# Graph attention with a feed-forward part: partial head outputs summed in place after the next maxima, and attention weights transposed pair by pair

## The chip, the cores and the metric

The kernel runs on one core of a Trainium2 chip. The metric is device time in microseconds (us) of one execution, the median of several runs. A core has five engines that run side by side and wait for one another through semaphores: PE (TensorE, matrix products; its weight loads are told apart as PEld), DVE (VectorE), ACT (ScalarE), POOL (GpSimd) and SP (SyncE, which issues DMAs here). Products and transposes of PE land in PSUM. DVE and ACT read it.

## The reference

Cut to what is computed (all in float32, 32 batches of 256 rows by 512 features, 8 heads of 64):

```python
pe = relu(layernorm(x))
edge = attn(lin(pe, q1), lin(pe, k1), lin(pe, v1), mask=adj.transpose)
edge = ln(edge + pe) * g1 + b1
upd  = attn(lin(pe, q2), lin(edge, k2), lin(edge, v2), mask=adj)
node = ln(pe + upd) * g2 + b2
out  = x + ln(node + lin(gelu(lin(node, w1)), w2)) * g3 + b3
# attn: softmax(q k^T / 8, masked) v, each head on its own
```

## The kernel before, in words

Every product is made in three, from operands split in a high and a low part, so that PE's fast format keeps float32's precision. The program has two stages, one after the other: attention (all 32 batches, two attentions each) and the feed-forward part (16 passes of 512 rows). The change touches the first stage and its hand-over to the second.

The first stage is a chain of 64 *halves*: one attention of one batch each. A first half (`h.att == 1`) computes edge features, a second half (`h.att == 2`) the node update of another batch, in turns. A half treats its 8 heads in two *quads* (`q` 0 and 1) of four heads, that is two *pairs* each (`p = 2q` and `2q + 1`). So there are 128 quads, and the same four come again and again: second half q 0, second half q 1, first half q 0, first half q 1. They are called quads A, B, C and D below. The order on each engine is written out by hand in `half(h)`. In one quad:

- PE makes the scores of both pairs (L922, into four banks `quad_ps`), then pieces of projections for a later half (L853 to L855), then the **transposes** of the attention weights (`transpose_probs`, L940), mixed with the transposes of two finished head pairs (`transpose_heads_halves`, L350), more projections, and the products of weights and values (`weigh_values`, L960 and L961) of either pair, which land in `heads_ps`.
- DVE makes the maxima of the four heads with their masks (L1210), later the low parts of the transposed weights (L1216), the rows of finished heads (L362), the low parts of projections (L1194, L1199), and in quads of some kinds moments of a layer norm (L380 to L386) and 32 by 32 block transposes (`turn_blocks`, L1247).
- ACT makes the exponentials (L1072), the high parts of the transposed weights (L1080) and of projections (L1061, L1065).

A weight tile has 128 partitions, and its transposes run as two streams on the two halves of PE's rows. Two halves must not write the same bank at the same time. So each pair is transposed in two steps, `own = 0` and `own = 1`, in which the halves write crossed banks, and step 1 waits for the semaphore `s_first_rows` (`probs_first_rows_transposed`) that the last transpose of step 0 raises. Heads do the same with `s_first_heads`.

`weigh_values` leaves each pair's output in `heads_ps` in two parts that have to be added, the one on the other 64 partitions. `heads_across` (ACT, L316) copies the part that lies across into `heads_part`, and `heads_sum` (DVE, L326) adds it to the part in place, into `heads_t`. There is one `heads_part`, so ACT's copy of a pair waits until DVE's sum of the pair before is done. Before the change, the sum of pair `2q` is DVE's last step of quad `q`, ahead of the next quad's maxima, and that of pair `2q + 1` follows those maxima:

```python
for u in range(q * QUAD, (q + 1) * QUAD):
    maxima(h, u)
ended = h if q else h.before
if ended is not None:
    late.heads_sum(dve, ended, (2 * q - 1) % PAIRS)
    inverse_sums(ended, (q - 1) % QUADS)
```

Of the kernel before, what the change touches and what calls it, by code (L numbers as in the profile page):

```python
# [8 lines left out]
ALU = mybir.AluOpType  # L9
# [3 lines left out]
P = 128  # L13
# [218 lines left out]
def at_least(engine, semaphore, value):  # L232

    if isinstance(value, int) and value <= 0:
        return
    engine.wait_ge(semaphore, value)


class Rows:
# [3 lines left out]
    def __init__(self, nc, ctx):  # L243
        def sb(name, shape, dt=F32):
            return ctx.enter_context(nc.sbuf_tensor(name, shape, dt))
# [30 lines left out]
        self.heads_part, self.heads_t = sb("heads_part", [P, N]), [sb(f"heads_t{i}", [P, N]) for i in range(2)]  # L276
# [31 lines left out]
    def heads_across(self, act, h, p):  # L308


        pair = h.pos * PAIRS + p
        act.wait_ge(self.s_pv, h.head0 + 2 * p + 2)
        at_least(act, self.s_heads_t, pair)
        for a in range(2):
            own, other = slice(a * HD, (a + 1) * HD), slice((1 - a) * HD, (2 - a) * HD)
            last = act.activation(self.heads_part[own, :], self.heads_ps[p % 2][other, a * N:(a + 1) * N], ACT.Copy)  # L316
        last.then_inc(self.s_heads_part, 1)

    def heads_sum(self, dve, h, p):

        pair = h.pos * PAIRS + p
        dve.wait_ge(self.s_heads_part, pair + 1)
        at_least(dve, self.s_rows_ps, pair - 1)
        for a in range(2):
            own = slice(a * HD, (a + 1) * HD)
            last = dve.tensor_tensor(self.heads_t[p % 2][own, :], self.heads_ps[p % 2][own, a * N:(a + 1) * N],  # L326
                                     self.heads_part[own, :], ALU.add)
        last.then_inc(self.s_heads_t, 1)
# [98 lines left out]
def attention_part(nc, x, adj, adj_t, w, columns, bv1_row, bv2_row, peeled_rows, node_rows, ff_columns, feed, late):  # L427


    with ExitStack() as ctx:  # L430
# [417 lines left out]
        def _(pe_eng):  # L848
# [77 lines left out]
            def transpose_probs(h, q, own):  # L926

                for p in (2 * q, 2 * q + 1):  # L930
                    if own:
                        pe_eng.wait_ge(s_first_rows, h.pos * PAIRS + p + 1)
                    else:
                        pe_eng.wait_ge(s_exp, h.head0 + 2 * p + 2)
                    for j in range(NT):
                        for t in range(NT):
                            for a in range(2):
                                u, half_rows = (2 * p + (a ^ own)) % QUAD, slice(a * HD, (a + 1) * HD)
                                first = j * N + t * P + a * HD
                                last = tr(quad_ps[u][:, first:first + HD],  # L940
                                          probs[half_rows, u, t, j * P:(j + 1) * P], ident[half_rows, half_rows])
                    if own:
                        last.then_inc(s_probs_t, 2)
                    else:
                        last.then_inc(s_first_rows, 1)
# [67 lines left out]
            def half(h):  # L1013
                for q in range(QUADS):
# [12 lines left out]
                    for own in range(2):  # L1027
                        transpose_probs(h, q, own)
                        if q or h.before is not None:
                            late.transpose_heads_halves(pe_eng, h if q else h.before, (2 * q - 2) % PAIRS, own)  # L1030
# [146 lines left out]
        def _(dve):  # L1177
# [144 lines left out]
            def half(h):  # L1322
                for q in range(QUADS):
# [6 lines left out]
                    if ended is not None:  # L1330
                        late.heads_sum(dve, ended, (2 * q - 1) % PAIRS)
                        inverse_sums(ended, (q - 1) % QUADS)
# [21 lines left out]
                    late.heads_sum(dve, h, 2 * q)  # L1354
# [17 lines left out]
def feed_forward_part(nc, x, node_rows, feed, late, row_vectors, out):  # L1372

    with ExitStack() as ctx:  # L1374
# [290 lines left out]
        def _(dve):  # L1665
# [11 lines left out]
            def setup():  # L1677
                late.heads_sum(dve, last_rows, PAIRS - 1)
# [169 lines left out]
```

## Time and profile before

| | |
|---|---|
| median of 3 runs | 3310.95 us (3308.97 to 3313.49) |
| the profiled execution: time | 3302.87 us |
| its span, first to last instruction | 3301.1 us |
| granted clock of PE, mean | 0.992 |
| PE busy | 3214.6 us, 97% |
| PE weight loads busy | 2821.5 us, 85% |
| DVE busy | 2266.7 us, 69% |
| ACT busy | 1507.4 us, 46% |
| POOL busy | 1486.1 us, 45% |

A row of the timeline gives the start from the span's start, the time from the start of its first instruction to the end of its last, engine, line, operation, tiles, form and the number of instructions merged, and in brackets the idle time of the engine before it and what ended it. Matmuls are pipelined: the next starts before the one ahead of it has ended, so PE's time is read from start to start. A wait in brackets counts only from the end of the record ahead, and is less than the delay of the start. A group row gives the busy time, the mean duration in ns, and the idle time just before its instructions.

### The profile page before, as it was taken

Reading aid. Unit: us, or ns where it says so; the run is one execution under the profiler, and the core shown is the slowest. Engines: PE = TensorE matmul, PEld = TensorE weight load, DVE = VectorE, ACT = ScalarE, POOL = GpSimd, SP = SyncE. Lnnn points to the kernel's source line nnn. Section 1 sums busy time; section 2 is a strip of 40 time slices with the busy share of each in tenths; the row PEclk is TensorE's granted clock in tenths of the full one; section 3 lists DMA queues with packets and bytes.
Section 4 is the critical chain, followed back from the end, with each engine's and each line's share of the span. In section 5 each row is a group of like instructions: output and inputs, shape, how many; then the busy total and the mean of one; then the engine's idle time right before and its main releaser. Section 6 shows DMA issues by size and latency. Waiting matters only on the chain. (4 is left out here: it accounts for less than half of the span.)

```text
span 3301.1 us, 66534 instructions
## 1 busy us (share of the span) xinstructions
PE 3214.6 (97%) x24140; PEld 2821.5 (85%) x24140; DVE 2266.7 (69%) x5751; ACT 1507.4 (46%) x4141; POOL 1486.1 (45%) x1130
## 2 busy tenths in 40 slices
PE   7999999999999999999999799999999999999998
PEld 7898988989999889888999688888888888888886
DVE  6788888888888888888888754444444444444444
ACT  5666666676766666666766621111111111111111
POOL 1455555565555555565555333333333333333334
PEclk9999999999999999999999899999999999999999
DMA  3222223223323223223322241111111111111110
GB/s 123 60 73 75 75 75 81 71 75 80 76 72 77 69 74 81 72 75 79 77 72 69 77 141 51 52 52 51 51 51 51 51 40 35 40 46 41 51 52 26
DMA packets 521809, 217.82 MB, mean 66 GB/s; under 512 B 385472, under 2 KB 465344, under 8 KB 521536
## 3 DMA queue, kind: packets, MB, share of 16 engines
q1 hardware_dynamic: 521536, 214.24, 24.3%
q8 instruction: 164, 2.69, 0.3%
q14 instruction: 109, 0.89, 0.1%
HBM read 148.14 MB, written 66.06 MB: 65 GB/s over the span
## 5 line engine op out<-in xcount | busy, mean ns | idle before, releaser
L853 PE MATMUL proj_ps<-matrices 128*128 128x256 f32 (+1 forms) x2560 | 808.1, 316 | 8.5 <-DVE matrices L1184 4.1
L854 PE MATMUL proj_ps<-matrices 128*128 128x256 f32 (+1 forms) x2560 | 781.0, 305 | 0.0
L855 PE MATMUL proj_ps<-matrices 128*128 128x256 f32 (+1 forms) x2560 | 779.5, 304 | 0.0
L1650 ACT ACTIVATE hid<-hid_ps,b_c 128x512 f32<-128x512 f32 x256 | 176.6, 690 | 1157.7 <-PE hid_ps L1593 1157.7
L1691 DVE CAST hid_hi<-hid 128x512 fp32r<-128x512 f32 x256 | 156.3, 611 | 713.6 <-ACT hid L1650 713.6
L853 PEld LDWEIGHTS proj_ps<-matrices 128*128 128x128 f32 x2560 | 488.4, 191 | 51.2 <-issue 10.0
L1072 ACT ACTIVATE probs<-quad_ps,neg_max 128x256 f32<-128x256 f32 x1024 | 468.6, 484 | 87.2 <-DVE neg_max L1210 78.2
L855 PEld LDWEIGHTS proj_ps<-matrices 128*128 128x128 f32 x2560 | 489.2, 191 | 21.6
L854 PEld LDWEIGHTS proj_ps<-matrices 128*128 128x128 f32 x2560 | 489.4, 191 | 15.7
L1210 DVE CUSTOM_DVE_ANT_0 quad_ps<-quad_ps,mask 128x256 f32<-128x256 f32 x1024 | 402.0, 458 | 12.7 <-PE quad_ps L922 9.0
L1591 PE MATMUL hid_ps<-z_t_hi,matrices 128*128 128x512 f32 x1024 | 399.6, 390 | 3.2 <-PEq L430 2.6
L1593 PE MATMUL hid_ps<-z_t_hi,matrices 128*128 128x512 f32 x1024 | 399.3, 390 | 0.0
L1592 PE MATMUL hid_ps<-z_t_lo,matrices 128*128 128x512 f32 x1024 | 399.3, 390 | 0.0
L1608 PE MATMUL out_ps<-matrices,hid_hi 128*128 128x512 f32 x1024 | 398.4, 389 | 0.0
L1609 PE MATMUL out_ps<-matrices,hid_hi 128*128 128x512 f32 x1024 | 398.4, 389 | 0.0
L1610 PE MATMUL out_ps<-matrices,hid_lo 128*128 128x512 f32 x1024 | 398.4, 389 | 0.0
L1540 POOL TENSOR_TENSOR rstd<-var,neg_half 128x4 f32<-128x4 f32 x15 | 15.3, 1018 | 748.9 <-DVE var L1707 748.9
L1216 DVE TENSOR_TENSOR probs_t_lo<-quad_ps,probs_t_hi 128x512 fp32r<-128x512 f32 x512 | 338.5, 682 | 18.8 <-ACT probs_t_hi L1080 18.5
L316 ACT ACTIVATE heads_part<-heads_ps 64x256 f32<-64x256 f32 x512 | 193.6, 378 | 281.0 <-DVE heads_t L326 188.6
L1080 ACT ACTIVATE probs_t_hi<-quad_ps 128x512 fp32r<-128x512 f32 x512 | 264.6, 604 | 43.1 <-PE quad_ps L940 43.0
L397 POOL TENSOR_SCALAR rows<-rows,row_mv,row_rstd 128x512 f32<-128x512 f32 x128 | 265.5, 2083 | 6.7
L1693 DVE TENSOR_TENSOR hid_lo<-hid,hid_hi 128x512 fp32r<-128x512 f32 x256 | 254.0, 992 | 8.8
(139 smaller groups left out, 6553.8 us busy)
## 6 DMA issues: line engine op xcount, KB each, us to landing
pe<-x SPq DMA_DIRECT2D x32, 512.0 KB, 3.6
pe_rows<-pe SPq DMA_DIRECT2D x32, 512.0 KB, 2.8
pe_again<-pe_rows SPq DMA_DIRECT2D x32, 512.0 KB, 4.0
node_rows<-rows SPq DMA_DIRECT2D x64, 256.0 KB, 2.9
z_blocks<-node_rows SPq DMA_DIRECT2D x64, 256.0 KB, 4.2
z<-node_rows SPq DMA_DIRECT2D x16, 1024.0 KB, 6.8
xr<-x SPq DMA_DIRECT2D x16, 1024.0 KB, 8.5
out<-xr SPq DMA_DIRECT2D x64, 256.0 KB, 2.0
```

Of the source, the lines that this page charges most:

```text
L853: mm(out, stat_hi, mov_hi, start=first, stop=False)
L854: mm(out, stat_hi, mov_lo, start=False, stop=False)
L855: return mm(out, stat_lo, mov_hi, start=False, stop=last)
L1072: last = act.activation(probs[:, u % QUAD, t, :], quad_ps[u % QUAD][:, t * N:(t + 1) * N], ACT.Exp, bias=neg_max[:, u % QUAD, t:t + 1], sc ...
L1210: last = dve.tensor_tensor_reduce(s, s, mask[h.slot][:, t, :], -SCALE, 3e38, ALU.add, ALU.min, neg_max[:, u % QUAD, t:t + 1])
L1216: dve.tensor_tensor(probs_t_lo[:, u % QUAD, :, :].rearrange("p t n -> p (t n)"), quad_ps[u % QUAD][:, :], probs_t_hi[:, u % QUAD, :, :].re ...
L1591: mm(o, feed.w1(0, d, f), z_t_hi[:, d, :], start=d == 0, stop=False)
L1592: mm(o, feed.w1(0, d, f), z_t_lo[:, d, :], start=False, stop=False)
L1593: last = mm(o, feed.w1(1, d, f), z_t_hi[:, d, :], start=False, stop=d == DC - 1)
L1608: mm(o, hid_hi[f % 2][:, s], feed.w2(0, f), start=f == 0, stop=False)
L1609: mm(o, hid_hi[f % 2][:, s], feed.w2(1, f), start=False, stop=False)
L1610: last = mm(o, hid_lo[f % 2][:, s], feed.w2(0, f), start=False, stop=f == FT - 1)
```

## The change

Four things change.

- `heads_part` is gone. ACT's copy (`heads_across`) writes into `heads_t[p % 2]`, and DVE's sum reads and writes that tile. ACT's copy now waits until PE has transposed the pair two before (`s_rows_ps`), which DVE's sum waited for until now, and no longer for the sum of the pair before.
- DVE's sum of pair `2q` moves from the end of quad `q` to behind the next quad's maxima, directly ahead of that of pair `2q + 1`. That of the very last half moves over the border into the feed-forward stage's `setup`.
- `transpose_probs` handles one pair at a time.
- PE's order in the transpose stretch becomes: step 0 of pair `2q`, step 0 of the heads, step 1 of pair `2q`, step 0 of pair `2q + 1`, step 1 of the heads, step 1 of pair `2q + 1`.

```diff
-        self.heads_part, self.heads_t = sb("heads_part", [P, N]), [sb(f"heads_t{i}", [P, N]) for i in range(2)]
+        self.heads_t = [sb(f"heads_t{i}", [P, N]) for i in range(2)]
...
         act.wait_ge(self.s_pv, h.head0 + 2 * p + 2)
-        at_least(act, self.s_heads_t, pair)
+        at_least(act, self.s_rows_ps, pair - 1)
...
-            last = act.activation(self.heads_part[own, :], self.heads_ps[p % 2][other, a * N:(a + 1) * N], ACT.Copy)
+            last = act.activation(self.heads_t[p % 2][own, :], self.heads_ps[p % 2][other, a * N:(a + 1) * N], ACT.Copy)
...
         dve.wait_ge(self.s_heads_part, pair + 1)
-        at_least(dve, self.s_rows_ps, pair - 1)
...
-                                     self.heads_part[own, :], ALU.add)
+                                     self.heads_t[p % 2][own, :], ALU.add)
...
-                    for own in range(2):
-                        transpose_probs(h, q, own)
-                        if q or h.before is not None:
-                            late.transpose_heads_halves(pe_eng, h if q else h.before, (2 * q - 2) % PAIRS, own)
+
+                    ended = h if q else h.before
+                    transpose_probs(h, 2 * q, 0)
+                    if ended is not None:
+                        late.transpose_heads_halves(pe_eng, ended, (2 * q - 2) % PAIRS, 0)
+                    transpose_probs(h, 2 * q, 1)
+                    transpose_probs(h, 2 * q + 1, 0)
+                    if ended is not None:
+                        late.transpose_heads_halves(pe_eng, ended, (2 * q - 2) % PAIRS, 1)
+                    transpose_probs(h, 2 * q + 1, 1)
...
                     if ended is not None:
+                        late.heads_sum(dve, ended, (2 * q - 2) % PAIRS)
                         late.heads_sum(dve, ended, (2 * q - 1) % PAIRS)
...
                     side_splits(h, q, 2)
-                    late.heads_sum(dve, h, 2 * q)
...
             def setup():
+                late.heads_sum(dve, last_rows, PAIRS - 2)
                 late.heads_sum(dve, last_rows, PAIRS - 1)
```

The transpose stretch of one quad on PE, with what each group waits for (L940 are weights, L350 heads; `exp_ready` is ACT's, `heads_t_ready` DVE's, the other two are PE's own). Before:

```order
6045 L855 MATMUL proj_ps<-matrices 128x256
6046 L940 MATMUL quad_ps<-ident,probs 128x64 [waits exp_ready]
6047 L940 MATMUL quad_ps<-ident,probs 128x64 x7
6048 L940 MATMUL quad_ps<-ident,probs 128x64 [waits exp_ready]
6049 L940 MATMUL quad_ps<-ident,probs 128x64 x7
6050 L350 MATMUL heads_ps<-ident,heads_t 128x64 [waits heads_t_ready]
6051 L350 MATMUL heads_ps<-ident,heads_t 128x64 x3
6052 L940 MATMUL quad_ps<-ident,probs 128x64 [waits probs_first_rows_transposed]
6053 L940 MATMUL quad_ps<-ident,probs 128x64 x7
6054 L940 MATMUL quad_ps<-ident,probs 128x64 [waits probs_first_rows_transposed]
6055 L940 MATMUL quad_ps<-ident,probs 128x64 x7
6056 L350 MATMUL heads_ps<-ident,heads_t 128x64 [waits first_heads_transposed]
```

The same stretch on PE as changed (L938 are the weights' transposes now, L349 the heads'):

```order
6045 L854 MATMUL proj_ps<-matrices 128x256
6046 L938 MATMUL quad_ps<-ident,probs 128x64 [waits exp_ready]
6047 L938 MATMUL quad_ps<-ident,probs 128x64 x7
6048 L349 MATMUL heads_ps<-ident,heads_t 128x64 [waits heads_t_ready]
6049 L349 MATMUL heads_ps<-ident,heads_t 128x64 x3
6050 L938 MATMUL quad_ps<-ident,probs 128x64 [waits probs_first_rows_transposed]
6051 L938 MATMUL quad_ps<-ident,probs 128x64 x7
6052 L938 MATMUL quad_ps<-ident,probs 128x64 [waits exp_ready]
6053 L938 MATMUL quad_ps<-ident,probs 128x64 x7
6054 L349 MATMUL heads_ps<-ident,heads_t 128x64 [waits first_heads_transposed]
6055 L349 MATMUL heads_ps<-ident,heads_t 128x64 x3
6056 L938 MATMUL quad_ps<-ident,probs 128x64 [waits probs_first_rows_transposed]
```

The number of transposes is the same. Between a pair's step 0 and the step 1 that waits for it stood 8 other transposes of weights and 4 of heads, and now only the 4 of heads.

DVE at the border of two quads, before (quad B begins at the maxima, `ISA ... 128x256`, of which there are eight):

```order
2009 L1194 SCALAR_TENSOR_TENSOR q_lo<-proj_ps,n2e_q_b_col,q_hi 128x256 [waits proj_hi_ready]
2010 L1194 SCALAR_TENSOR_TENSOR q_lo<-proj_ps,n2e_q_b_col,q_hi 128x256
2011 L326 TENSOR_TENSOR heads_t<-heads_ps,heads_part 64x256 [waits rows_transposed,heads_part_ready]
2012 L326 TENSOR_TENSOR heads_t<-heads_ps,heads_part 64x256
2013 L1210 ISA quad_ps,neg_max<-quad_ps,mask 128x256 [waits scores_done]
...
2027 L1210 ISA quad_ps,neg_max<-quad_ps,mask 128x256
2028 L1210 ISA neg_max 128x1
2029 L326 TENSOR_TENSOR heads_t<-heads_ps,heads_part 64x256 [waits rows_transposed,heads_part_ready]
2030 L326 TENSOR_TENSOR heads_t<-heads_ps,heads_part 64x256
2031 L1223 RECIPROCAL inv_sums<-sums 128x2x4 [waits exp_ready]
```

The same place on DVE as changed (L325 is the sum now):

```order
2009 L1198 SCALAR_TENSOR_TENSOR q_lo<-proj_ps,n2e_q_b_col,q_hi 128x256 [waits proj_hi_ready]
2010 L1198 SCALAR_TENSOR_TENSOR q_lo<-proj_ps,n2e_q_b_col,q_hi 128x256
2011 L1214 ISA quad_ps,neg_max<-quad_ps,mask 128x256 [waits scores_done]
...
2025 L1214 ISA quad_ps,neg_max<-quad_ps,mask 128x256
2026 L1214 ISA neg_max 128x1
2027 L325 TENSOR_TENSOR heads_t<-heads_ps,heads_t 64x256 [waits heads_part_ready]
2028 L325 TENSOR_TENSOR heads_t<-heads_ps,heads_t 64x256
2029 L325 TENSOR_TENSOR heads_t<-heads_ps,heads_t 64x256 [waits heads_part_ready]
2030 L325 TENSOR_TENSOR heads_t<-heads_ps,heads_t 64x256
2031 L1227 RECIPROCAL inv_sums<-sums 128x2x4 [waits exp_ready]
```

The sum ahead of the maxima has moved behind them, and the second sum no longer waits for PE's transposes.

## Rows read from the trace of the kernel before

**Rows 1.** The page: busy time, share of the span and instructions of each engine
```profile
PE 3214.6 (97%) x24140; PEld 2821.5 (85%) x24140; DVE 2266.7 (69%) x5751; ACT 1507.4 (46%) x4141; POOL 1486.1 (45%) x1130
```

**Rows 2.** Windows of the even middle: length, busy time and count by engine, PE clock, DMA
```profile
600.00:1000.00 400.00, 393.86 (x3951) 361.93 (x3948) 345.39 (x1045) 273.98 (x829) 225.22 (x177) 1.00 0.29 75
```

**Rows 3.** Timeline of PE, transpose stretch of a quad A
```profile
1031.37 0.71 PE L940 MATMUL quad_ps<-ident,probs 64*128 64x64 f32 x16
1031.92 0.29 PE L350 MATMUL heads_ps<-ident,heads_t 64*128 64x64 f32 x4
```

**Rows 4.** Timeline of PE, the quad B, C and D that follow
```profile
1045.25 0.46 PE L940 MATMUL quad_ps<-ident,probs 64*128 64x64 f32 x8
1045.91 0.46 PE L940 MATMUL quad_ps<-ident,probs 64*128 64x64 f32 x8 [0.20 <-ACT probs L1072]
1046.20 0.28 PE L350 MATMUL heads_ps<-ident,heads_t 64*128 64x64 f32 x4
1046.33 0.67 PE L940 MATMUL quad_ps<-ident,probs 64*128 64x64 f32 x16
...
1059.39 0.46 PE L940 MATMUL quad_ps<-ident,probs 64*128 64x64 f32 x8
1060.31 0.46 PE L940 MATMUL quad_ps<-ident,probs 64*128 64x64 f32 x8 [0.46 <-ACT probs L1072]
1060.61 0.29 PE L350 MATMUL heads_ps<-ident,heads_t 64*128 64x64 f32 x4
...
1073.95 0.46 PE L940 MATMUL quad_ps<-ident,probs 64*128 64x64 f32 x8
1074.92 0.29 PE L350 MATMUL heads_ps<-ident,heads_t 64*128 64x64 f32 x4
```

**Rows 5.** Timeline of DVE, start of that quad B
```profile
1040.25 0.84 DVE L326 TENSOR_TENSOR heads_t<-heads_ps,heads_part 64x256 f32<-64x256 f32 x2
1041.13 0.43 DVE L1210 CUSTOM_DVE_ANT_0 quad_ps<-quad_ps,mask 128x256 f32<-128x256 f32 x1
...
1044.22 0.85 DVE L326 TENSOR_TENSOR heads_t<-heads_ps,heads_part 64x256 f32<-64x256 f32 x2
```

**Rows 6.** Timeline of ACT, end of that quad B's exponentials, first copy behind them
```profile
1045.62 0.23 ACT L1072 ACTIVATION_READ_ACCUMULATOR probs<-quad_ps,neg_max 128x1 f32 x1
...
1046.79 0.60 ACT L1080 ACTIVATE probs_t_hi<-quad_ps 128x512 fp32r<-128x512 f32 x1 [0.20 <-PE quad_ps L940]
```

**Rows 7.** Timeline of DVE, the block transposes and sum of that quad C
```profile
1054.11 0.71 DVE L1247 STREAM_TRANSPOSE turned<-blocks 128x512 f32<-128x512 f32 x1
...
1058.62 0.86 DVE L326 TENSOR_TENSOR heads_t<-heads_ps,heads_part 64x256 f32<-64x256 f32 x2
```

**Rows 8.** Block transposes (L1247), whole kernel: idle time of DVE before them (us, times)
```profile
  DMA blocks<-edge_rows: 7.2, 9
```

**Rows 9.** Groups of DVE: the maxima and the sums, whole kernel
```profile
L1210 DVE CUSTOM_DVE_ANT_0 quad_ps<-quad_ps,mask 128x256 f32<-128x256 f32 x1024 | 402.0, 458 | 12.7 <-PE quad_ps L922 9.0
L326 DVE TENSOR_TENSOR heads_t<-heads_ps,heads_part 64x256 f32<-64x256 f32 x512 | 214.8, 419 | 34.0 <-ACT heads_part L316 30.5
```

**Rows 10.** Timeline of PE, last quad of the first stage and first product behind it
```profile
1880.23 0.69 PE L940 MATMUL quad_ps<-ident,probs 64*128 64x64 f32 x8 [3.25 <-ACT probs L1072]
1882.05 0.69 PE L940 MATMUL quad_ps<-ident,probs 64*128 64x64 f32 x8 [1.13 <-ACT probs L1072]
1882.53 0.42 PE L350 MATMUL heads_ps<-ident,heads_t 64*128 64x64 f32 x4
...
1891.48 0.77 PE L1591 MATMUL hid_ps<-z_t_hi,matrices 128*128 128x512 f32 x1 [2.58 <-PEq L430]
```

**Rows 11.** Timeline of DVE, end of the first stage
```profile
1888.04 0.86 DVE L326 TENSOR_TENSOR heads_t<-heads_ps,heads_part 64x256 f32<-64x256 f32 x2 [0.84 <-ACT heads_part L316]
1888.93 0.20 DVE L1223 RECIPROCAL inv_sums<-sums 128x8 f32<-128x8 f32 x1
```

More of the change, by code:

```diff
@@ L924, in scores, with transpose_probs @@
                 last.then_inc(s_scores, 1)
[L926 to L945, printed above, removed]
+            def transpose_probs(h, p, own):
+                if own:
+                    pe_eng.wait_ge(s_first_rows, h.pos * PAIRS + p + 1)
+                else:
+                    pe_eng.wait_ge(s_exp, h.head0 + 2 * p + 2)
+                for j in range(NT):
+                    for t in range(NT):
+                        for a in range(2):
+                            u, half_rows = (2 * p + (a ^ own)) % QUAD, slice(a * HD, (a + 1) * HD)
+                            first = j * N + t * P + a * HD
+                            last = tr(quad_ps[u][:, first:first + HD],
+                                      probs[half_rows, u, t, j * P:(j + 1) * P], ident[half_rows, half_rows])
+                if own:
+                    last.then_inc(s_probs_t, 2)
+                else:
+                    last.then_inc(s_first_rows, 1)
             def weigh_values(h, p):
```

## The prediction

> **What bounds the kernel now.** I read the page first: PE is busy 97% of the span and DVE 69% [rows 1]. A busy PE is not yet a bound PE, so the windows of the even middle come next: PE 394 of 400 us at full clock, DVE 345, ACT 274 [rows 2]. PE is the path, and only what shortens or lengthens PE's own sequence counts. The change leaves the projections and products alone and works on one short stretch per quad, the transposes, so I read that stretch start to start in the timeline of one cycle of four quads.
>
> In quad A nothing is late: 16 transposes of weights take 0.55 us to the first of the heads [rows 3]. In B the same distance is 1046.20 - 1045.25 = 0.95, in C 1.22, in D 0.97 [rows 4]. So B loses 0.40, C 0.67, D 0.42, together 1.49 us a cycle, and the brackets name ACT's exponentials of the second pair as the cause (they show less, 0.20, 0.46 and 0.20, since they count from the end of a record). ACT in turn follows DVE: in B the maxima begin at 1041.13, in the shadow of a sum that began at 1040.25 [rows 5], 0.88 us that the change takes away. There are 1024 maxima, eight to a quad, hence 128 quads [rows 9]; 30 cycles of the middle read like this one, but for C. 0.2% of this kernel, 6.6 us, is about what a measurement can tell from no change.
>
> **The change, part by part.**
>
> *Sum of pair 2q behind the maxima.* Two halves of 0.42 us [rows 9], about 0.85 a sum. In B and D the maxima, and with them the exponentials, come 0.80 earlier (0.03 to 0.05 before that DVE is still at low parts of a projection, which end at 1040.3, where the sum began [rows 5]). That is more than the 0.40 that PE waits, so that wait goes entirely. What is late next is DVE's second sum: it now ends at 1044.22 - 0.80 + 1.70 = 1045.12 [rows 5], and PE asks for it after the first 8 transposes, at 1045.25 + 0.25 = 1045.50. Not late. In A the maxima wait for PE's scores already, and nothing is won.
>
> *Quad C.* Here the block transposes stand between sum and maxima, and they wait for a DMA. They start at 1054.11 with no wait shown [rows 7], while 9 others wait 7.2 us for the DMA [rows 8]; all of those stand in C. So in 21 C's the transposes can come between 0 (the blocks landed just then) and 0.85 us earlier. At 0.85 the 0.67 goes away; sums end at 1059.48, before PE's 1059.64 [rows 4, 7]. At 0 they end 0.85 later, at 1060.33, PE stands there as long as now, and the stretch behind is 0.17 longer than before, a difference of 0.54 a quad, 11 us in 21. I take near the upper end, 0.6 to 0.7, since 9 waits in 30 have a mean of 0.8 and the others none, and since the chain that feeds the DMA starts with PE's first finished pair, which comes earlier. In the 9 late C's I take 0.2 won.
>
> *In place.* No instruction is added. ACT no longer waits for the sum of the pair before. That ACT wait ends where exponentials wait for maxima anyway: cost and gain nothing, the maxima cover it. If the maxima came 0.8 us earlier still, ACT's copy of 0.8 us would be next. Its new wait, for the transposes of the pair two before, was over a projection piece ago.
>
> *The pairs' order.* Before, 12 other transposes stood between step 0 of a pair and its step 1; now only 4 do, those of heads. The first 8 transposes have a record of 0.46 us from first start to last end [rows 4]. Step 1 could start 0.25 (8 transposes, by half of A's 16 [rows 3]) plus 0.13 (4 of heads, 1046.20 to 1046.33 [rows 4]) after that first start, at 0.38. But its semaphore is raised only when the last has ended, at 0.46, and a waiting PE starts some 0.06 later: ACT's last exponential ends at 1045.85 [rows 6], PE's transposes start at 1045.91 [rows 4]. So PE waits for itself: 0.46 + 0.06 - 0.38 = 0.14, with rounding **0.15 us**, twice a quad. Below, 0.08, were the waking free. Above, 0.20: the eight transposes behind a wait take 0.29 to the heads instead of 0.25 [rows 4], as if weights were loaded again. I take 0.15, the one that the rows make up. Nothing hides it: PE is the path, and behind the waiting transpose stand all of PE's projections. ACT's first copy [rows 6] comes earlier by 0.1, which nobody on the path waits for.
>
> The rows' record of 0.46 ends 0.22 us after the last transpose began. The Trainium skill (TensorE: Matmul & The Clock Gate, Single matmul latency) gives (398 + N)/2.4 ns for one warm matmul, 0.19 us at 64 columns; by that, an estimate, a wait would be 0.12 and the whole 8 us better. The same page (Step-by-step: what each phase is for) says that a drain is hidden only because the next matmul does not wait for it, which is what this order gives up; the trace has no such wait to show either.
>
> *Sum.* A: +0.30. B: 0.30 - 0.40 = -0.10. D: -0.12. Over 30 cycles that is +2.4 us. C: 21 times 0.30 - 0.60 = -0.30, makes -6.3, and 9 times -0.2, makes -1.8. The middle: **-5.7**.
>
> *The 8 quads at the ends.* In the last one PE has nothing else to do and waits 3.25 and 1.13 us for exponentials [rows 10]; all 0.85 us comes through, less 0.3 for the waits, say -0.55. Six of the eight are of this kind, two like A: -2.7.
>
> *The border.* The first stage ends with DVE's sum and reciprocal at 1889.13, PE's next product follows at 1891.48, behind the sequencer [rows 10, 11]. The sum goes to the next stage, where PE works on two hidden tiles before it asks for it. The stage then ends with PE's own products, some 0.5 us earlier: -0.5.
>
> Total -5.7 - 2.7 - 0.5 = -8.9, say **-9 us**. The profiled execution (3302.87) would come to 3294; it stands 8 us under the median of the runs shown, and the forecast goes by that median: 3310.95 - 9 = **3302 us**.
>
> **The rivals.**
>
> 1. *PE's wait for itself is long* (slower). Place: ahead of each step 1, 254 times. From 0.19 us on, the gain is eaten; from 0.21 the kernel is slower by over 6.6 us. At 0.25 it would be +25 - 9 = +16: 3327. For it: a PE that starts from standstill needs longer for its first eight [rows 4]. Against: the rows give 0.14, and the upper bound made of them is 0.20. Chance 0.15.
> 2. *The wait for itself is short*, 0.10: -9 - 13 = -22, 3289. For it: the record's end is what bounds it from below, at 0.08. Against: ACT's copy, too, starts behind the record's end. Chance 0.15.
> 3. *Quad C is held by its DMA* and not by DVE: the 11 us stay away, +2: 3313, no change that can be told. For it: the 9 waits [rows 8]. Against: 21 without one. Chance 0.25.
>
> That the change doesn't do what it says is excluded by the order of instructions above.
>
> **How the numbers follow.** The forecast has 0.45, of which 0.07 lies within 6.6 us. Faster by over 0.2%: 0.38 + 0.15 = 0.53. Within: 0.07 + 0.25 = 0.32. Slower: 0.15. The range takes in both bounds of the wait short of their ends: 0.09 gives -24, 3287, and 0.20 gives +4, 3315. What lies outside is most of rival 1 and the edge of 2, 0.2.
>
> **What would show it.** In the profile of the changed kernel, in A, from the first transpose of weights to the first product behind the stretch: 0.3 us more than now. In B and D the exponentials' wait is gone from the brackets, and the maxima start 0.8 us earlier against the scores. Step 1 starts 0.53 us after its pair's step 0 where nothing else is late. Step right, size wrong: another distance there, worth 2.5 us for each 0.01. C is wrong if maxima there start as late as now, or if PE waits for DVE's sums. The forecast falls if DVE's low parts or rows of heads end later than PE's products need them: new waits at L960.

## The result, and the profile after

The changed kernel takes **3293.11 us** (median of 6 runs, 3289.81 to 3300.19), the kernel before it 3310.69 on the same chip (6 runs, 3308.28 to 3317.09). The ratio is 0.9947, with an interval of 0.9934 to 0.996: faster by half a percent. The profiled execution of after took 3293.30 us and has a span of 3291.5 us at a mean granted clock of 0.993. Against the span before of 3301.1 that is 9.6 us less, while the medians differ by 17.6. Where the other 8 us lie is a question for the experiments.

The page of after, busy time by engine, answers to [rows 1]:

```profile
PE 3231.4 (98%) x24140; PEld 2831.7 (86%) x24140; DVE 2268.3 (69%) x5751; ACT 1516.6 (46%) x4141; POOL 1487.8 (45%) x1130
```

The instructions are the same in number; waits went. PE's busy time rose by 16.8 us all the same, as the new waits lie under the ends of its records and count as busy. PE's timeline of after, the transpose stretches of a quad A and of the B behind it, answers to [rows 3, 4]:

```profile
1028.28 0.46 PE L938 MATMUL quad_ps<-ident,probs 64*128 64x64 f32 x8
1028.58 0.29 PE L349 MATMUL heads_ps<-ident,heads_t 64*128 64x64 f32 x4
1028.81 0.71 PE L938 MATMUL quad_ps<-ident,probs 64*128 64x64 f32 x16
1029.36 0.29 PE L349 MATMUL heads_ps<-ident,heads_t 64*128 64x64 f32 x4
1029.59 0.47 PE L938 MATMUL quad_ps<-ident,probs 64*128 64x64 f32 x8
...
1042.48 0.46 PE L938 MATMUL quad_ps<-ident,probs 64*128 64x64 f32 x8
1042.78 0.29 PE L349 MATMUL heads_ps<-ident,heads_t 64*128 64x64 f32 x4
1043.01 0.71 PE L938 MATMUL quad_ps<-ident,probs 64*128 64x64 f32 x16
1043.56 0.29 PE L349 MATMUL heads_ps<-ident,heads_t 64*128 64x64 f32 x4
1043.78 0.46 PE L938 MATMUL quad_ps<-ident,probs 64*128 64x64 f32 x8
```

A and B now read alike. Step 1 begins 0.53 us after step 0 (1028.81 - 1028.28). The 12 transposes between them need 0.43 here: 0.30 for the eight (1028.58 - 1028.28), which follow other work, and 0.13 for the heads. So PE stands 0.10 us, and no bracket says so, as that is shorter than the tail of the records. Another 0.05 comes behind the wait: the eight of step 1 take 0.30 as well, where eight that directly follow others take 0.25 (the 16 of step 1 and the next step 0 take 0.55, 1029.36 - 1028.81). Together that is 0.15 for each step 1. B's wait for exponentials is gone. DVE's timeline shows why, start of that quad B, beside [rows 5]:

```profile
1036.43 0.88 DVE L1198 SCALAR_TENSOR_TENSOR q_lo<-proj_ps,n2e_q_b_col,q_hi 128x256 fp32r<-128x256 f32 x2
1037.43 0.43 DVE L1214 CUSTOM_DVE_ANT_0 quad_ps<-quad_ps,mask 128x256 f32<-128x256 f32 x1
...
1040.46 1.74 DVE L325 TENSOR_TENSOR heads_t<-heads_ps,heads_t 64x256 f32<-64x256 f32 x4
```

The maxima follow the low parts directly, and both sums, 1.74 us, stand behind them. Against the end of the scores the maxima of B and D start 0.92 us earlier than before (medians, from 0.25 behind it to 0.67 ahead of it). Quad C is the exception, as before. Of 28 C's in the even middle, 6 are late, like this one (PE, then DVE):

```profile
1624.92 0.46 PE L938 MATMUL quad_ps<-ident,probs 64*128 64x64 f32 x8
1626.63 0.34 PE L349 MATMUL heads_ps<-ident,heads_t 64*128 64x64 f32 x4 [1.25 <-DVE heads_t L325]
```

```profile
1620.47 0.71 DVE L1251 STREAM_TRANSPOSE turned<-blocks 128x512 f32<-128x512 f32 x1 [2.15 <-DMA blocks<-edge_rows]
...
1624.83 1.75 DVE L325 TENSOR_TENSOR heads_t<-heads_ps,heads_t 64x256 f32<-64x256 f32 x4
```

The block transposes wait for their DMA, maxima and sums move with them, and PE now stands at the heads for the sums, where before it stood at the weights for the exponentials. The waits of PE, whole kernel (us, times, longest), before and after:

```profile
PE quad_ps L940 <- ACT probs L1072: 48.5, 98, 4.6
```

```profile
PE heads_ps L349 <- DVE heads_t L325: 15.1, 17, 1.5
...
PE quad_ps L938 <- ACT probs L1076: 6.8, 3, 3.6
```

Per quad, from the first transpose of weights to the first product behind the stretch, over quads 8 to 119 (medians in us; C in brackets also the mean). "Middle" is the time from quad 8 to quad 120, "late" counts the C's among 28 whose stretch is over 2.35 us, which only those reach where the blocks land late. The "margin" is the median time from the issue of the last piece of the block load on SP to C's first scores on PE. The column "clock" counts places in the middle where PE's granted clock stands at half, the lower of its two levels, for 3.4 us:

| kernel | A | B | C | D | middle | late | margin | clock |
|---|---|---|---|---|---|---|---|---|
| before | 1.39 | 1.80 | 2.07 (2.32) | 1.81 | 1597.17 | 9 | 2.83 | 1 |
| before, profiled again | 1.40 | 1.81 | 2.13 (2.50) | 1.82 | 1608.88 | 13 | 2.83 | 5 |
| after | 1.70 | 1.70 | 1.80 (2.06) | 1.70 | 1590.83 | 6 | 3.14 | 0 |
| sums alone | 1.40 | 1.40 | 2.71 (2.52) | 1.40 | 1589.63 | 17 | 2.45 | 3 |
| order alone | 1.69 | 1.69 | 1.85 (2.08) | 1.80 | 1595.00 | 7 | 3.11 | 0 |
| in place alone | 1.39 | 1.79 | 2.20 (2.43) | 1.80 | 1605.32 | 12 | 2.84 | 4 |
| steps adjacent | 1.95 | 1.94 | 1.95 (1.98) | 1.94 | 1610.07 | 1 | 3.63 | 0 |
| free cycle | 1.40 | 1.40 | 1.40 | 1.40 | 1561.52 | 0 | 2.46 | 0 |
| free cycle, pairs | 1.70 | 1.70 | 1.70 | 1.70 | 1584.36 | 0 | 3.14 | 0 |

The late C's follow the margin. In every kernel of the table that load is issued 19.0 to 19.1 us (median) after the first transpose of quad A. In the first seven DVE takes up the blocks 2.9 to 5.0 us after the issue; what differs is when PE comes to C. The smaller the margin, the more C's are late: 17 at 2.45 us, 9 to 13 at 2.83, 6 and 7 at 3.1, 1 at 3.63. No run moved the load alone. In the two free cycles the maxima no longer stand behind these blocks.

### The profile page after: what moved, and what is told of

Read it like the earlier page. It is cut to its first block and busy times, and to the rows that moved or that the text cites. A ratio compares the mean times of both kernels' runs of the same rounds, so it can differ in the third digit from the quotient of the medians.

```text
span 3291.5 us, 66279 instructions
## 1 busy us (share of the span) xinstructions
PE 3231.4 (98%) x24140; PEld 2831.7 (86%) x24140; DVE 2268.3 (69%) x5751; ACT 1516.6 (46%) x4141; POOL 1487.8 (45%) x1130
## 5 line engine op out<-in xcount | busy, mean ns | idle before, releaser
L316 ACT ACTIVATE heads_t<-heads_ps 64x256 f32<-64x256 f32 x512 | 193.8, 379 | 124.1 <-PE heads_ps L959 109.5
```

## The experiments

Theory 1 is the prediction's: the pairs' order costs a wait of PE for itself, 0.15 us twice a quad, and the moved sum pays for it. First the parts, each by itself.

| kernel | median us (runs' range) | ratio (interval) |
|---|---|---|
| order_alone | 3298.96 (3297.69 to 3300.36) | 0.9967 (0.9954 to 0.998) |
| sums_alone | 3291.15 (3285.67 to 3295.1) | 0.9943 (0.9931 to 0.9955) |
| in_place_alone | 3309.32 (3306.88 to 3311.38) | 0.9998 (0.9989 to 1.0007) |
| steps_adjacent | 3312.27 (3311.37 to 3313.61) | 1.0007 (0.9998 to 1.0015) |
| before_again | 3310.03 (3303.07 to 3315.83) | 0.9996 (0.9988 to 1.0005) |
| after_turn_late | 3351.56 (3348.43 to 3352.58) | 1.0123 (1.0108 to 1.0139) |
| before_turn_late | 3351.09 (3350.1 to 3353.53) | 1.0124 (1.0108 to 1.0139) |
| sums_by_place | 3306.8 (3304.2 to 3308.24) | 0.9988 (0.9979 to 0.9997) |
| mask_behind_residual | 3418.2 (3415.74 to 3421.35) | 1.0331 (1.0317 to 1.0345) |
| free_cycle | 3261.5 (3260.16 to 3262.56) | 0.9854 (0.9839 to 0.9869) |
| free_cycle_pairs | 3286.77 (3286.47 to 3288.51) | 0.9933 (0.992 to 0.9947) |

**order_alone.** The kernel before with the change's order on PE; sums and `heads_part` as before.

```diff
-                    for own in range(2):
-                        transpose_probs(h, q, own)
...
+                    transpose_probs(h, 2 * q, 0)
...
+                    transpose_probs(h, 2 * q, 1)
+                    transpose_probs(h, 2 * q + 1, 0)
...
+                    transpose_probs(h, 2 * q + 1, 1)
```

> Only PE's transposes are made pair by pair; the sums and heads_part stay as before. Theory 1 (each step 1 makes PE wait 0.155 us for itself, twice a quad; the order only covers ACT's lateness): from the first transpose to the first product behind the stretch 1.70 us in A, B and D (1.39, 1.80, 1.81 before) and about 1.8 in C (2.07), a cycle of four quads shorter by about 0.2 us, the kernel by 5 to 10 us: 3301 to 3306. Theory 2 (the earlier maxima bring all of the gain and the order only costs): B and D above 1.80, the kernel slower than before. Theory 3 (the order is what brings the whole 17 us): 3294.

The median came out lower than expected, 11.8 us under before, though the profiled span (3297.8) is only 3.3 us under that of before. Its timeline of PE, a quad B:

```profile
1046.16 0.46 PE L939 MATMUL quad_ps<-ident,probs 64*128 64x64 f32 x8
1046.46 0.29 PE L350 MATMUL heads_ps<-ident,heads_t 64*128 64x64 f32 x4
1046.69 0.71 PE L939 MATMUL quad_ps<-ident,probs 64*128 64x64 f32 x16
```

PE now asks for the second pair 0.82 us after the first's start instead of 0.30 after it, and in B its exponentials, by which the old order lost 0.40, are there by then: the wait for itself lies beside the wait for ACT, and the two don't add. So this part, which I had put down as pure cost, gains 0.11 in B and 0.24 in the mean of C, leaves D as it was (the second pair's exponentials are still 0.07 late there), and only A loses 0.30. It also thins out the late C's, 7 instead of 9 or 13, none over 2.74 us where before reaches 3.43, with no place at half clock. Its five executions lie within 2.7 us, where 23 of before lie within 10.8. That accounts for the sign of what the median gains beyond the span. The margin says why. A's stretch is 0.30 us longer, B's 0.11 shorter, and the load is issued 0.09 earlier, 18.99 us after A's first transpose instead of 19.08: the DMA has 0.28 us more (3.11 against 2.83). Part of what PE loses in A it gets back in C.

**sums_alone.** In place, and the sums behind the maxima, with the old order of PE.

```diff
+                        late.heads_sum(dve, ended, (2 * q - 2) % PAIRS)
                         late.heads_sum(dve, ended, (2 * q - 1) % PAIRS)
...
-                    late.heads_sum(dve, h, 2 * q)
```

> The sums move behind the maxima and are made in place, PE's order stays as before. Theory 1: no wait for itself, and none for the exponentials in B and D: 1.39 us in A, B and D, some 1.5 to 1.6 in C, a cycle shorter by 1.0 to 1.3 us, the kernel by 25 to 40 us: 3271 to 3286, clearly faster than the changed kernel. Theory 3 (the order brings the gain, the sums nothing): within 3 us of the kernel before. A rival inside theory 1: PE reaches C earlier, so C waits for the block DMA more often and gives back up to 0.5 us each, 3290.

The main number missed: 3291.15, the same as the whole change. A, B and D are as expected, 1.40 each. C is not: 2.71. DVE's and PE's timelines of one C:

```profile
1104.24 0.71 DVE L1246 STREAM_TRANSPOSE turned<-blocks 128x512 f32<-128x512 f32 x1 [3.19 <-DMA blocks<-edge_rows]
```

```profile
1108.48 0.46 PE L939 MATMUL quad_ps<-ident,probs 64*128 64x64 f32 x8 [0.76 <-ACT probs L1071]
1110.30 0.46 PE L939 MATMUL quad_ps<-ident,probs 64*128 64x64 f32 x8 [1.36 <-ACT probs L1071]
```

The idle time of DVE ahead of the block transposes, whole kernel, is now

```profile
  DMA blocks<-edge_rows: 61.8, 30
```

against 7.2 in 9 [rows 8] and, in after, 33.1 in 30. PE saves 0.40 us in B and so reaches C sooner, but the load is issued no sooner: 19.07 us after A's first transpose, as before (19.08), and the margin falls from 2.83 to 2.45. From here on every gain ahead of C turns into waiting for this DMA. That is rival 3 of the prediction, in a kernel that the prediction had no row for.

**in_place_alone.** `heads_part` gone, nothing else moved (the first five pieces of the change's diff).

```diff
-        at_least(act, self.s_heads_t, pair)
+        at_least(act, self.s_rows_ps, pair - 1)
...
-        at_least(dve, self.s_rows_ps, pair - 1)
```

> The kernel before with ACT's copy written into heads_t and the sum made in place, all sums at their old places, PE's order as before. Theory 1: ACT's wait for the sum of the pair before ends where exponentials wait for maxima anyway, so nothing changes: 3305 to 3314, stretches 1.39, 1.80, 2.07, 1.81 at their medians. Rival: ACT's earlier copy lets DVE's second sum or the exponentials start earlier, B and D below 1.75 and the kernel 5 us or more faster.

3309.32, no change. In place is the condition for putting the two sums side by side, and has no time of its own.

**steps_adjacent.** The change, with step 1 right behind step 0 and heads behind both.

```diff
+                    for pair in range(2):
+                        transpose_probs(h, 2 * q + pair, 0)
+                        transpose_probs(h, 2 * q + pair, 1)
+                        if ended is not None:
+                            late.transpose_heads_halves(pe_eng, ended, (2 * q - 2) % PAIRS, pair)
```

> The changed kernel with the heads' four transposes behind step 1 instead of between step 0 and step 1, so that nothing stands between the steps. Theory 1: each wait grows by the 0.127 us of the heads to 0.28 us, the stretch is 1.95 us in A, B and D instead of 1.70, 254 waits make 32 us: 3325, slower than the kernel before. Rival (the 0.31 us that the stretch grew by in A is not a wait for itself but a cost of the switches between heads and weights, or of DVE's sums): 3290 to 3296, as the changed kernel.

```profile
1038.83 0.99 PE L938 MATMUL quad_ps<-ident,probs 64*128 64x64 f32 x16
1039.66 0.29 PE L349 MATMUL heads_ps<-ident,heads_t 64*128 64x64 f32 x4
1039.79 0.95 PE L938 MATMUL quad_ps<-ident,probs 64*128 64x64 f32 x16
1040.57 0.29 PE L349 MATMUL heads_ps<-ident,heads_t 64*128 64x64 f32 x4
```

Sixteen transposes take one record of 0.99 us instead of 0.71: 0.28 more, of which PE stands 0.23, and the slower start behind the wait is 0.05. Step 1 starts where it starts in after, 0.53 behind step 0 (1039.66 - 1038.83 less the 0.30 that eight transposes take to the heads behind them). The distance is the same whether 8 or 12 transposes are issued in it: the four of heads between the steps are hidden in it, and without them it is all wait. In the second pair, whose step 0 directly follows the heads, the distance is 0.48 (1040.57 - 1039.79 less 0.30). The stretch is 0.25 longer, 1.95, and the kernel 19 us slower than after, not the 32 expected: A, B and D lose 0.25 each, but C's mean falls from 2.06 to 1.98, as only one C is late.

**before_again.** The kernel before, unchanged, to have a second profile of it.

> The kernel before once more, unchanged, for a second profile of it. The profiled execution of before stood 8 us under its own median, and the two profiled spans differ by 9.6 us where the medians differ by 17.6. Theory A (executions of the kernel before differ by how late the block DMA lands ahead of C, and the profiled one was a lucky one): this profile has C quads with a longer mean stretch than 2.32 us and a span above 3303, with A, B and D unchanged at 1.39, 1.80, 1.81. Rival (profiling itself shortens it, or the difference lies in the feed-forward stage): the same span within 2 us, or a longer second stage than 1413.5 us.

Its median is that of before, but its profiled span is 3313.2, 12.1 us over the first profile, and 11.7 of them lie in the middle. The table above says in what: 13 late C's instead of 9, and five places at half clock instead of one. PE's timeline ahead of one of them, and windows around it (length, busy time and count of PE, PEld, DVE, ACT, POOL, granted clock, DMA share, GB/s):

```profile
548.98 0.46 PE L940 MATMUL quad_ps<-ident,probs 64*128 64x64 f32 x8 [0.23 <-ACT probs L1072]
550.80 0.54 PE L940 MATMUL quad_ps<-ident,probs 64*128 64x64 f32 x8 [1.37 <-ACT probs L1072]
```

```profile
540.00:551.00 11.00, 9.40 (x94) 8.68 (x94) 7.89 (x27) 6.13 (x23) 5.32 (x5) 1.00 0.23 36
551.00:554.40 3.40, 3.40 (x40) 3.28 (x37) 2.62 (x6) 2.85 (x7) 0.36 (x1) 0.51 0.28 80
554.40:560.00 5.60, 5.60 (x48) 5.46 (x48) 4.15 (x11) 3.42 (x8) 3.28 (x4) 1.00 0.26 97
```

Behind this late C, PE runs 3.4 us at half clock, which costs 1.7 us of full speed. Five of them are 8.5 us, against 1.7 in the first profile: 6.8 of the 11.7. The longer C's, 0.18 in the mean of 28 or 5 us, are the rest; the first part of a slow place is counted in them too, so the two overlap somewhat. Five places are more than usual: the mean granted clock of this execution is 0.990, and 0.9918 over 53 executions of the kernel before.

**after_turn_late and before_turn_late.** If the DMA is what holds C, the block transposes should not stand ahead of C's maxima. Both kernels move `turn_blocks` behind the maxima and sums of C.

```diff
+                    if q == 0 and h.att == 1 and not h.is_first and not h.is_second:
+                        turn_blocks(h.side)
...
-                    if q == QUADS - 1 and h.att == 2 and h.turn is not None:
-                        turn_blocks(h.turn)
```

> The changed kernel with DVE's block transposes of quad C moved from ahead of its maxima to behind them and the two sums. Theory 1 (C is held by the block DMA, which then nobody on the path waits for; each step 1 still costs 0.155 us): the stretch is 1.70 us in C as in A, B and D, with no C near 3 us, no drop of the clock in the middle. New cost: POOL's split of the blocks is 4 to 5 us later, so PE waits some 0.4 us for it in C and D's maxima may come later: 3285 to 3300. Rival (C's lateness is in the exponentials or sums, not in the DMA): C's stretch still reaches 3 us in some quads.

> The kernel before with the same move alone. If the spread between its executions (3304 to 3315 us) and its two profiles (3301 and 3313) come from late block DMAs in C and the clock that falls behind them: C at 1.39 us, no C near 3 us, no drop of the clock in the middle, executions within 4 us of one another; B and D still at 1.80. 3275 to 3290 if POOL's later split costs nothing, up to 3305 if it makes D's maxima late. Rival: the same spread, then it has another source.

Both lost 1.2%. C is healed (1.69 in one, 1.39 in the other), but D rose to 2.84 and 2.97. POOL's split of the turned blocks starts later, its addition of the residual (L372) stands behind that, DVE's moments wait for it, and D's maxima stand behind the moments. Waits of PE for POOL's matrices appear too, in after_turn_late 22.3 us in 30. Expected was 3300 and 3305 at most. One expectation on before_turn_late held: its four executions lie within 3.4 us of one another, where the 15 of before beside them lie within 9.1. But its profile still has five places of half clock, behind D's in which PE stood 0.50 and 1.36 us, and all four executions have nearly the same mean clock, 0.990 or 0.991. Late C's are gone in it. This fits the late C's, which come and go with the DMA, as the source of the spread; four executions are too few to show it.

**sums_by_place.** Not the change's order but the old one, in place, the sum of pair `2q` behind the maxima only in B and D, and the block transposes late.

```diff
+                        if q:
+                            late.heads_sum(dve, ended, (2 * q - 2) % PAIRS)
...
+                    if q == 0 and h.att == 1 and not h.is_first and not h.is_second:
+                        turn_blocks(h.side)
...
+                    if q == QUADS - 1:
+                        late.heads_sum(dve, h, 2 * q)
```

> PE's order as before, sums in place, the sum moved behind the maxima only where it held them up (B and D), early in A and C, and the block transposes of C behind maxima and sum. Theory 1: no wait in any stretch, 1.39 us in all four, a cycle of 55.25 us instead of 57.3 were nothing else late: 3250. Known risk: POOL finishes the blocks' split 5 us later, its residual 1 us later, and D's maxima follow it: up to 0.7 us a cycle, 3270. Faster than the changed kernel either way.

A, B and C are 1.39, 1.40, 1.39; D keeps 2.59, and the kernel gains 0.1%, far from the 3270 expected at worst. POOL's and DVE's timelines of one D:

```profile
1064.30 0.61 POOL L806 CAST matrices<-turned 128x512 fp32r<-128x512 f32 x1 [8.76 <-DVE turned L1246]
...
1068.29 1.93 POOL L760 TENSOR_SCALAR mask<-adj_raw 128x512 bf16<-128x512 f32 x1
1070.30 2.54 POOL L372 TENSOR_TENSOR rows<-rows,pe_again 128x512 f32<-128x512 f32 x2
```

```profile
1072.87 1.29 DVE L379 BATCH_NORM_STATS2 row_stats<-rows 128x6 f32<-128x512 f32 x2 [2.33 <-POOL rows L372]
```

A mask of 1.93 us stands on POOL ahead of the residual, for which DVE waits 2.33.

**mask_behind_residual.** The same, with that mask behind the residual on POOL.

```diff
+                    if h.att == 1 and not h.is_first and not h.is_second:
+                        build_mask(2, h.batch - 1, h.head0)
```

> As sums_by_place, with POOL's mask in first halves built behind the residual instead of ahead of it, into a gap of 1.9 us. If POOL's delay made D late there: D back at 1.39 us, 3250 to 3256. Against: the load of adj is issued later, and the block load of D behind it on SP's queue; if that is what counts, D is later than in sums_by_place and the kernel 5 to 20 us slower than it.

All four quads read 1.40, and yet the kernel is 3.3% slower, with the cycle at 61.06 us in the mean; 5 to 20 us had been expected in the worst case. The idle time of DVE ahead of the block transposes, and a wait of PE, whole kernel:

```profile
  DMA blocks<-pe_rows: 123.3, 29
```

```profile
PE proj_ps L851 <- DVE k_lo L1192: 106.3, 30, 4.8
```

The other transposes' blocks now land late. SP issues its DMAs in order, and ahead of theirs stands the load of the next adjacency, which waits until the old mask has been built: moving the mask on POOL moved every DMA behind that wait. PE stands 3 to 5 us a cycle for it, and its granted clock falls to half in 22 places of the middle, 17 of 3.4 us and 5 of 6.8.

**free_cycle and free_cycle_pairs.** The first is mask_behind_residual with that load behind SP's stores and block loads. The second has the change's order of PE besides.

```diff
+                        store_pe(h.batch + 1, 1 - h.par)
+                    if h.turn is not None:
+                        load_blocks(h.turn)
+                    if h.ahead:
...
-                    if h.ahead:
-                        store_pe(h.batch + 1, 1 - h.par)
-                    if h.turn is not None:
-                        load_blocks(h.turn)
```

> As mask_behind_residual, and SP's load of adj in first halves is issued behind the block load of D instead of ahead of it, so that the block load no longer waits for POOL's later mask. Theory 1: the waits for k_lo in D, which followed late blocks there, go away, the stretches stay at 1.39 us in all four quads, the cycle is 55.25 to 55.6 us (57.3 before): 3250 to 3262, the fastest of all. Rival: POOL is now the bound of D in another way, cycle 57 us or more, 3300.

> free_cycle with PE's transposes made pair by pair as in the change. Nothing in the stretch is late there, so the order can cover nothing and its price stands alone: 1.70 us instead of 1.39 in all four quads, 254 waits of 0.155 us, 39 us more than free_cycle, so 3289 to 3301. Rival (PE's waits are absorbed by other slack, since cycles are set by DVE, POOL or DMA): less than 15 us more.

free_cycle is the best version of the study, **3261.5 us**, 1.46% under before and 31.6 us under the change. The block transposes wait 0.7 us once, no C is late, and the clock doesn't fall in the middle. The 1.46% belong to all its edits together; the load's move was not tried without the mask's. PE's timeline of a quad D in it, and of one in free_cycle_pairs:

```profile
1054.06 0.71 PE L938 MATMUL quad_ps<-ident,probs 64*128 64x64 f32 x16
1054.61 0.29 PE L349 MATMUL heads_ps<-ident,heads_t 64*128 64x64 f32 x4
1054.73 0.67 PE L938 MATMUL quad_ps<-ident,probs 64*128 64x64 f32 x16
```

```profile
1067.33 0.46 PE L937 MATMUL quad_ps<-ident,probs 64*128 64x64 f32 x8
1067.63 0.29 PE L349 MATMUL heads_ps<-ident,heads_t 64*128 64x64 f32 x4
1067.86 0.71 PE L937 MATMUL quad_ps<-ident,probs 64*128 64x64 f32 x16
```

Here nothing else is late in either, and the pairs' order has its plain price: 1.70 instead of 1.40 a quad, 1.2 us a cycle, of which 0.82 reach the cycle (55.76 to 56.58). The other 0.38 had been lost before too, in a wait for POOL's matrices, once a cycle in free_cycle:

```profile
1043.26 0.28 PE L853 MATMUL proj_ps<-matrices 128*128 128x256 f32 x1
1043.75 0.36 PE L851 MATMUL proj_ps<-matrices 128*128 128x256 f32 x1 [0.21 <-POOL matrices L808]
```

This start comes 0.49 behind the one ahead, where 0.12 is the rule; a later PE finds the matrices ready. In the kernel the pairs' order costs 25.3 us (22.8 in the middle), where 39 had been expected.

## Why the prediction came out as it did

**PE's wait for itself: right in size, and partly by luck.** Predicted 0.15 us twice a quad; A went from 1.39 to 1.70, 0.155 each, step 1 0.53 behind step 0 (forecast: 0.46 + 0.06). But the 0.14 of standing was taken against a distance of 0.38, and step 0's eight need 0.30, not 0.25, so the distance is 0.43 and PE stands 0.10. The other 0.05 is the slower start behind the wait, which the prediction knew only as a reason for its upper bound. The two errors cancel. steps_adjacent and the last pair of kernels show it from two more sides, and rival 1 (0.19 and more) and rival 2 (0.10) fall. The Trainium skill's latency of one warm matmul (TensorE: Matmul & The Clock Gate, Single matmul latency) led to an estimate of 0.12. The page gives that latency for one bf16 matmul over the full array; for these float32 transposes over 64 rows the trace has 0.155, and it decides.

**B and D: right.** Predicted -0.10 and -0.12, measured -0.10 and -0.11. But the two edits overlap there: the order alone already turns B's 1.80 into 1.69, and the sums alone, 1.40, would give four times that. The maxima came 0.92 us earlier against the scores, not 0.80.

**C: right in the profiled pair, in part by luck.** Predicted -0.30 in 21 and -0.2 in 9, in the mean -0.27; the mean fell from 2.32 to 2.06, -0.26. Against the second profile of before, 2.50, it would be -0.44. The prediction took the number of late C's as given; it follows the margin, which PE's own wait in A raises. The maxima of C come 0.48 earlier against the scores (0.64 to 0.16 us behind their end), between the bounds of 0 and 0.85. What I had named as its failure happened in part: PE waits for DVE's sums, 15.1 us in 17. Rival 3 is not what the changed kernel shows, but it is what sums_alone ran into at C.

**The middle: right.** Predicted -5.7 for 30 cycles, measured 1597.17 to 1590.83, -6.3 for the 28 of quads 8 to 120. One place at half clock, 1.7 us, is in it.

**The ends: about right.** Predicted -2.7 for 8 quads. The 15 from 0 to 8 and from 120 to 127 together gave -3.2 (133.22 to 132.16 and 105.19 to 103.02).

**The border: this step failed.** It said that the sum's way over the border would end the stage 0.5 us earlier. PE's last product did end 10.15 us earlier (1888.90 to 1878.75, its next start less the gap), but PE's gap behind it grew from 2.58 [rows 10] to 3.88:

```profile
1882.63 0.66 PE L1595 MATMUL hid_ps<-z_t_hi,matrices 128*128 128x512 f32 x1 [3.88 <-PEq L429]
```

DVE's sum was not what held the next stage. SP waits for the last store of node rows to land before it goes on (`store_node`). SP's timeline of the border, before and after:

```profile
1887.16 1.26 SPq L421 DMA_DIRECT2D node_rows<-rows  x2
1891.18 0.90 SPq L1471 DMA_DIRECT2D xr<-ffn_w  x2
```

```profile
1878.30 1.26 SPq L420 DMA_DIRECT2D node_rows<-rows  x2
1882.33 0.90 SPq L1475 DMA_DIRECT2D xr<-ffn_w  x2
```

In both kernels the next stage's first DMA is issued 4.02 us after the last store of node rows, and PE's first product follows 0.30 later. That store moved by only 8.86 us, and so did the stage behind it (1891.48 to 1882.63): 1.3 us of the gain were lost at the border, none won. The feed-forward stage behind it gave another 0.7. What holds that store was not looked into.

**From span to median: this step failed, and it is the larger one.** By its steps the forecast was 9 us for the profiled execution, and the two spans differ by 9.6. I then set it against a median 8 us higher, as if what lay between the two were a constant. It isn't. Two profiles of the kernel before lie 12.1 us apart, by late C's (9 and 13) and places of half clock (1 and 5), and the change has fewer of either: after's profiled time is its median within 0.2 us, with 6 and none. So 17.6 us instead of 9. The mean granted clock of each execution (1 is full speed) tells how much of that is clock: 0.9918 over 53 executions of the kernel before, 0.9932 over six of after. The difference, 0.0014 of 3300 us, is an estimate of 5 of the 17.6 us. The first profiled execution of before, at 0.992, had no better clock than the others, so the 8 us by which it stood under the median lie in waits. That these are late C's is seen in the two profiles only, and after was profiled once.

Put by its parts, order_alone gives 11.8 us of the median, sums_alone 19.6, and both together 17.6: either takes out the same lateness, and they don't add up. The second on top of the first gains 5.8, the first on top of the second loses 2.0, which is within what the two medians leave open. The margins fit this: 2.83 us before, 2.45 with the moved sums alone, 3.11 with the pairs' order alone, 3.14 with both.

## What to carry to other kernels

- Two steps of PE of which the second waits for the first need something independent between them. Here the wait costs 0.28 us with nothing between; the four transposes of heads fill 0.13 of it, and the other 0.15 shows in no bracket. Read it from start to start.
- When a kernel has one late place in a cycle, an edit that speeds up the other places moves its gain there: look at what that place waits for, here a DMA behind POOL and SP, before counting the gain. Here moving the wait from queue to queue cost 1.2% and 3.3%; with the load at its root moved as well, the whole came to 1.5% under before.
- A wait of PE ahead of a place that is just in time is not all loss: from sums_alone to the change, 0.3 us each in A and B gave the DMA 0.7 us more margin, and the late C's fell from 17 to 6.
- Before a forecast from one profile is set against a median that lies elsewhere, ask what differs between the two, and profile the unchanged kernel twice.

## What the hardware showed that was not expected

- PE starts a transpose that waits for an earlier step 0.53 us after the first of that step's eight began, with 8 or with 12 issued in between, and 0.48 after it where the eight directly followed other transposes. Behind such a wait eight transposes take 0.30 us instead of 0.25, so the wait costs 0.05 more than PE stands.
- PE's granted clock fell to its lower level, 1.2 of 2.4 GHz, for 3.4 us behind late C's in which PE had stood 1.36 or 1.37 us, mostly after a shorter stand (0.23 us in the one shown), and came back to full while PE was busy. Two of the five places of before_again have only the one stand in their brackets. Not every such C is followed by it: of 13 in sums_alone only three are. After a late C with one wait of 1.25 us, window 1626.00 to 1629.40 of after, it stayed at full:

```profile
1626.00:1629.40 3.40, 2.77 (x44) 2.63 (x45) 2.96 (x9) 3.34 (x10) 1.24 (x1) 1.00 0.25 65
```

- Two executions of the same kernel differ by 12 us in span with the same instructions, and 11.7 of them lie in the stretch where one DMA is only just in time, 2.83 us ahead of C's scores at its issue, with 3.0 to 5.0 us until DVE takes the blocks up.
